# Masked softmax in a decoder layer: exponentials written in place in PSUM, normalised by VectorE instead of ScalarE

## The chip, the core and the metric

The kernel runs on one core of a Trainium2 chip. The metric is the device time of the whole kernel in microseconds, the median of several executions. TensorE (PE) multiplies and transposes, VectorE (DVE) and ScalarE (ACT) do the elementwise work and may read and write PSUM, GpSimd (POOL) works on SBUF alone, SyncE (SP) issues transfers.

## What is computed

A decoder layer on x of shape (4, 256, 256): masked self-attention with rotary embedding and a choice of key chunks, a cross-attention-like block, and a feed-forward layer with one expert per token. The part that matters here is the softmax of the self-attention, with 16 heads of size 128, for each of 4 batches:

```python
gate = jnp.einsum('bnhd,bshd->bhsn', kmean, q)
...
_, idx = jax.lax.top_k(gate, min(TOPK, N))
...
scores = jnp.einsum('bshd,bthd->bhst', q, k) * scale
scores = jnp.where(mask, scores, -jnp.inf)
probs = jax.nn.softmax(scores, axis=-1)
o = jnp.einsum('bhst,bthd->bshd', probs, v).reshape(B, S, N_HEADS * HEAD_DIM)
return o @ wo
```

## The kernel before

The self-attention runs as 32 steps: 4 batches b of 8 steps l, each step for two heads; v = 8 b + l numbers them through. The first and the last batch are written out, the two between are a hardware loop. No scheduler is involved: each engine has its own instruction list in the order of the code, and semaphores join them. Scores of a step lie in two of the four PSUM banks of `sc` (the even steps use banks 0 and 1 of them, the odd steps 2 and 3). The 256 query rows are two tiles of 128 partitions; because of causality the first needs 128 columns of keys and the second 256, so a head has 384 columns in its bank: columns 0 to 127 and 128 to 383.

One step v goes through the engines so:

- PE: `scores(v)` (lines 936 to 945), the projections of Q (and K) for a later step (`project`, lines 912 to 934), `transpose_probs(v - 1)` (lines 947 to 953: six transposes from `probs` in SBUF back into the score banks of step v - 1), `output(v - 2)` (line 972, adds to the layer's output), `weigh(v - 1)` (lines 955 to 963, values times transposed probabilities into the bank `ot`).
- DVE: `softmax_max` (lines 616 to 639: chunk choice, mask and row minimum; 14 instructions, the last ones on the score banks), cosine parts of the rotary embedding, `reciprocals` (line 643), `ot_lo(v - 1)` (line 647: the low part of the split of `ot`), chunk sums, and then the work of the batch before, `post_dve`, a different piece in each l (layer norm, cross-attention, expert choice), and in the first batch the low parts of the weights (line 530).
- ACT: the rotated halves of the projections (`halves`, lines 377 and 378), the copy of the transposed probabilities to SBUF (line 422), four exponentials (lines 427 and 429), `product_hi` (line 371: the high part of `ot` of step v - 1), four copies with a scale that normalise `probs` in SBUF (lines 443 and 444), and pieces of the batch before (`post_act`).
- POOL: the rest of the rotary embedding (lines 284 and 287) and 32 multiplications of the expert weights (line 322).

The exponentials read the scores in PSUM and write `probs` in SBUF, with row sums as accumulator outputs; so they wait (line 424) until the transposes of the step before have read `probs`. PE needs `oT_lo(v - 1)` for `output(v - 1)` and `weigh(v)`, both one step later. In step l = 7 a transposition of `post` into `ot` (line 1052) also waits for it.

Of the kernel before, what the change touches and what calls it, by code (L numbers as in the profile page):

```python
# [5 lines left out]
B, S, H = 4, 256, 256  # L6
# [5 lines left out]
P = 128  # L12
# [27 lines left out]
def program(nc, x, ctxT, smask, kmask, wq, wk, wv, wo, xw, ffw, ffscale, masks, tables, consts, causal, out, scratch):  # L40
# [15 lines left out]
    with ExitStack() as ctx:  # L56
# [28 lines left out]
        probs, pT = pp[:, 0:2], pp[:, 2:4]  # L85
# [120 lines left out]
        def need(eng, s, n):  # L206

            if not isinstance(n, int) or n > 0:
                eng.wait_ge(s, n)
# [151 lines left out]
        def _(act):  # L361
# [41 lines left out]
            def body(b, first, last):  # L403
                for l in range(STEPS):
# [16 lines left out]
                        qq = (l - 1) % 2  # L421
                        nc.scalar.activation(pT[:, :, :], sc[:, 2 * qq:2 * qq + 2, 0:384], ACT.Copy).then_inc(probsT_ready, 1)  # L422
                    act.wait_ge(row_min_ready, v + 1)
                    need(act, probsT_in_bank, v)
                    q = l % 2
                    for h in range(2):
                        nc.scalar.activation(probs[:, h, 0:P], sc[:, 2 * q + h, 0:P], ACT.Exp, bias=nm[q][:, h:h + 1],  # L427
                                             scale=-1.0, accum_out=sums[q][:, h:h + 1])
                        last_i = nc.scalar.activation(probs[:, h, P:384], sc[:, 2 * q + h, P:384], ACT.Exp,  # L429
                                                      bias=nm[q][:, 2 + h:3 + h], scale=-1.0, accum_out=sums[q][:, 2 + h:3 + h])  # L430
                    last_i.then_inc(exp_ready, 1)

                    def product_hi():

                        act.wait_ge(product_in_bank, v)
                        need(act, output_added, v - 1)
                        copy_ot(oT_hi[:, :, :].rearrange("p k s -> p (k s)"), oT_hi_ready)

                    if not (first and l == 0) and not (last and l == 7):
                        product_hi()  # L440
                    act.wait_ge(recips_ready, v + 1)
                    for h in range(2):
                        nc.scalar.activation(probs[:, h, 0:P], probs[:, h, 0:P], ACT.Copy, scale=rsum[q][:, h:h + 1])
                        last_i = nc.scalar.activation(probs[:, h, P:384], probs[:, h, P:384], ACT.Copy, scale=rsum[q][:, 2 + h:3 + h])  # L444
                    last_i.then_inc(probs_ready, 1)
                    if last and l == 7:
                        product_hi()
                    if first and l in LATE_HI:
                        split_hi(LATE_HI[l])
# [49 lines left out]
        def _(dve):  # L499
# [140 lines left out]

            def reciprocals(v, l):
                dve.wait_ge(exp_ready, v + 1)
                nc.vector.reciprocal(rsum[l % 2], sums[l % 2]).then_inc(recips_ready, 1)  # L643

            def ot_lo(v1):
                dve.wait_ge(oT_hi_ready, v1 + 1)
# [531 lines left out]
```

## Time and profile before

| | |
|---|---|
| median of 3 executions | 388.66 us (386.99 to 389.46) |
| span of the profiled execution | 386.7 us |
| PE busy, instructions | 313.8 us (81%), 2029 |
| DVE busy, instructions | 244.9 us (63%), 846 |
| ACT busy, instructions | 226.0 us (58%), 617 |
| POOL busy, instructions | 187.2 us (48%), 184 |
| attention steps | from about 25 to 302 us of the span |
| granted PE clock, mean | 0.931 of full speed |

The times of the trace are microseconds from the span's start. An instruction's row names the line of the kernel, and in brackets, where there is one, the idle time of the engine just before it and whose end stopped that idle time. All `tensor_tensor` instructions of DVE carry the line of their helper, 501, so they are told apart by what they write: `oT_lo`, `kt`, `qs`. ACT's exponentials have a second row each, the read of the accumulator.

### The profile page before, as it was taken

What the parts mean: (1) busy time and instruction counts of PE and PEld (TensorE: products, weight loads), DVE (VectorE), ACT (ScalarE), POOL (GpSimd) and SP (SyncE); (2) the same over time, 40 slices, a digit from 0 to 9 for tenths busy, and PEclk for the clock granted to TensorE, in tenths of its full rate; (3) what the DMA queues carried; (4) which work ended last, traced back from release to release, by engine and by line L of the source; (5) the groups of instructions that cost most, each with busy time, mean ns of one, the idle gap of its engine ahead of it and who ended that gap; (6) DMA issues with size and microseconds to landing.
All of it is one profiled execution on the core that took longest, in us unless ns stands there. A gap on an engine that the chain in (4) does not pass through costs nothing.

```text
span 386.7 us, 6916 instructions
## 1 busy us (share of the span) xinstructions
PE 313.8 (81%) x2029; PEld 275.2 (71%) x2031; DVE 244.9 (63%) x846; ACT 226.0 (58%) x617; POOL 187.2 (48%) x184
## 2 busy tenths in 40 slices
PE   1997898699999798999979899997978233289990
PEld 0766787699888687988878798986867123168880
DVE  3567778765567687576768768685764538065560
ACT  3677878578686859768685976868566010120000
POOL 4446475555368636555864655586440013500034
PEclk9999999899999899999989999998989855699997
DMA  7993000680000000000000000000000000320002
GB/s 254 384 413 119 0 2 0 207 325 17 0 2 3 1 0 3 0 0 0 0 0 0 0 2 0 3 0 3 0 0 3 0 0 28 109 90 0 0 27 81
DMA packets 6250, 20.04 MB, mean 52 GB/s; under 512 B 784, under 2 KB 3024, under 8 KB 5200
## 3 DMA queue, kind: packets, MB, share of 16 engines
q1 hardware_dynamic: 4336, 15.75, 11.1%
q0 software_dynamic: 1040, 2.95, 2.1%
q10 hardware_dynamic: 848, 1.03, 0.8%
q8 instruction: 12, 0.20, 0.2%
q14 instruction: 14, 0.11, 0.1%
HBM read 17.60 MB, written 2.13 MB: 51 GB/s over the span
## 4 chain that ended last, share of the span: by engine, by line
PE 36%; DVE 28%; ACT 16%; issue 11%; POOL 5%; DMA 2%; DVEq 1%; ACTq 0%; POOLq 0%
PE banks L1107 9%; PE banks L926 5%; PE banks L961 4%; ACT pp L429 4%; ACT oT_hi L371 3%; PE banks L972 3%; DVE post L544 3%; ACT pp L427 3%; DVE banks L637 3%; DVE small L633 3%; PE banks L932 2%; PE banks L943 2%; DVE oT_lo L501 2%; PE banks L962 2%; DVE small L536 2%
## 5 line engine op out<-in xcount | busy, mean ns | idle before, releaser
L284 POOL TENSOR_TENSOR qs<-qs,tab_sb 128x512 f32<-128x512 f32 (+1 forms) x48 | 53.7, 1118 | 44.9 <-ACT qs L378 44.9
L961 PE MATMUL banks<-pp,values 128*128 128x256 f32 x128 | 42.9, 419 | 13.9 <-ACT pp L422 12.6
L287 POOL TENSOR_TENSOR qs<-qs 128x512 f32<-128x512 f32 x32 | 41.6, 1301 | 18.4 <-DVE qs L501 15.1
L322 POOL TENSOR_TENSOR experts<-experts,ffn_sb 128x512 f32<-128x512 f32 (+1 forms) x32 | 44.9, 1405 | 2.1 <-DVE ffn_sb L501 2.1
L377 ACT ACTIVATE qs<-banks 64x512 f32<-64x512 f32 (+1 forms) x48 | 25.1, 523 | 34.0 <-PE banks L926 28.1
L943 PE MATMUL banks<-kt,qs 128*128 128x264 f32 x128 | 43.6, 423 | 0.0
L972 PE MATMUL banks<-w_hi,oT_hi 128*128 128x256 f32 x128 | 39.0, 305 | 1.9 <-DVE oT_lo L501 1.9
L427 ACT ACTIVATE pp<-banks,small 128x128 f32<-128x128 f32 x64 | 23.5, 367 | 22.8 <-DVE small L637 22.3
L972 PE MATMUL banks<-w_lo,oT_hi 128*128 128x256 f32 x128 | 36.1, 282 | 0.0
L972 PE MATMUL banks<-w_hi,oT_lo 128*128 128x256 f32 x128 | 35.8, 280 | 0.0
L1107 PE MATMUL banks<-experts,pp 128*128 x156 | 34.4, 380 | 0.8 <-DVE pp L840 0.8
L961 PEld LDWEIGHTS banks<-pp,values 128*128 128x128 f32 x128 | 20.1, 197 | 18.9 <-ACT pp L422 16.1
L501 DVE TENSOR_TENSOR oT_lo<-banks,oT_hi 128x512 fp32r<-128x512 f32 x32 | 22.1, 691 | 17.9 <-ACT oT_hi L371 17.9
L1107 PEld LDWEIGHTS banks<-experts,pp 128*128 128x128 f32 x156 | 29.3, 190 | 5.1 <-issue 1.3
L444 ACT ACTIVATE pp<-pp,small 128x256 f32<-128x256 f32 x64 | 32.5, 509 | 0.0
L952 PE MATMUL banks<-con_all,pp 128*128 128x128 f32 x192 | 28.0, 284 | 5.5 <-ACT pp L444 5.5
L643 DVE RECIPROCAL small<-small 128x4 f32<-128x4 f32 x32 | 5.7, 178 | 40.1 <-ACT pp L429 40.1
L429 ACT ACTIVATE pp<-banks,small 128x256 f32<-128x256 f32 x64 | 30.4, 475 | 0.0
L637 DVE CUSTOM_DVE_ANT_1 banks<-banks,small 128x256 f32<-128x256 f32 x64 | 26.1, 449 | 5.8 <-DVE small L633 5.8
L962 PEld LDWEIGHTS banks<-pp,values 128*128 128x128 f32 x128 | 25.9, 203 | 4.0
L926 PE MATMUL banks<-xnT_hi,w_hi 128*128 128x256 f32 x128 | 27.8, 299 | 0.6 <-issue 0.6
L276 POOL TENSOR_TENSOR small<-small,con_all 128x2 f32<-128x2 f32 x12 | 2.3, 195 | 53.1 <-DVE small L539 53.1
(165 smaller groups left out, 885.1 us busy)
## 6 DMA issues: line engine op xcount, KB each, us to landing
experts<-in_masks_dram SPq DMA_DIRECT2D x8, 1024.0 KB, 5.9
experts<-in_wq_dram SPq DMA_DIRECT2D x4, 512.0 KB, 13.4
experts<-in_wo_dram SPq DMA_DIRECT2D x4, 512.0 KB, 12.9
rows<-in_x_dram SPq DMA_DIRECT2D x1, 768.0 KB, 14.5
xscore<-scratch_rows SPq DMA_DIRECT2D x2, 264.0 KB, 3.6
xscore<-scratch_rows ACTq DMA_DIRECT2D x2, 264.0 KB, 3.9
experts<-in_wk_dram SPq DMA_DIRECT2D x1, 512.0 KB, 4.4
tab_sb<-in_tables_dram SPq DMA_DIRECT2D x1, 512.0 KB, 8.5
```

The lines of the kernel that those rows point to most:

```text
L284: nc.gpsimd.tensor_tensor(sw, sw, (sin_sb if width == 1 else sinq_sb)[:, :].unsqueeze(1).to_broadcast([P, width, S]), ALU.mult).then_inc(s ...
L287: nc.gpsimd.tensor_tensor(dst, dst, sw, ALU.add).then_inc(rotation_done, 1)
L322: nc.gpsimd.tensor_tensor(e_ap, e_ap, tern_flat, ALU.mult).then_inc(experts_ready, 1)
L427: nc.scalar.activation(probs[:, h, 0:P], sc[:, 2 * q + h, 0:P], ACT.Exp, bias=nm[q][:, h:h + 1], scale=-1.0, accum_out=sums[q][:, h:h + 1])
L429: last_i = nc.scalar.activation(probs[:, h, P:384], sc[:, 2 * q + h, P:384], ACT.Exp, bias=nm[q][:, 2 + h:3 + h], scale=-1.0, accum_out=su ...
L637: i = nc.vector.tensor_tensor_reduce(out=view, in0=view, in1=selb[:, h].unsqueeze(2).to_broadcast([P, NCH, CHUNK]), scale=1.0, scalar=3.0e ...
L926: i = mm(proj[:, bk, h * S:(h + 1) * S], w(f"Q{g}", a)[:, kc * 512 + hh * D:kc * 512 + (hh + 1) * D], (xnT_hi if c == 0 else xnT_lo)[:, kc ...
L943: mm(bk[:, P:P + S + NCH], qt[:, q, h, P:S], kt[:, g % 2, :], start=True, stop=False)
L961: mm(ot[:, h * S:(h + 1) * S], values[:, 0, g * D:(g + 1) * D], pT[:, h, 0:S], start=True, stop=False)
L962: i = mm(ot[:, h * S + P:(h + 1) * S], values[:, 1, g * D:(g + 1) * D], pT[:, h, S:384], start=False, stop=True)
L972: i = mm(y[:, t, :], (oT_hi, oT_lo)[a][:, h, t * P:(t + 1) * P], w(f"O{l // 2}", c)[:, hh * H:(hh + 1) * H], start=(l == 0 and h == 0 and ...
L1107: i = mm(sums_flat[:, bass.ds(cols[k], H)], stage_x[:, k, kc, :], experts[:, bass.ds(exs[k], 1), kc, :].rearrange("p a n -> p (a n)"), sta ...
```

## The change

The four exponentials of a step write back into the score banks they read, and no longer wait for the transposes of the step before. The four ScalarE copies that normalised `probs` are gone. In their place `reciprocals` on VectorE goes on, behind the reciprocal, with two `tensor_tensor` multiplications that read the exponentials in PSUM, take the reciprocal row sums as a second input that is broadcast along the columns, and write the normalised `probs` in SBUF. Each multiplication covers both heads: 2 x 128 columns and 2 x 256 columns. The wait for the transposes of the step before now stands ahead of them on VectorE. In the very last step `product_hi` of ScalarE, which stood behind the normalisation there, follows the exponentials.

```diff
                     act.wait_ge(row_min_ready, v + 1)
-                    need(act, probsT_in_bank, v)
                     q = l % 2
                     for h in range(2):
-                        nc.scalar.activation(probs[:, h, 0:P], sc[:, 2 * q + h, 0:P], ACT.Exp, bias=nm[q][:, h:h + 1],
+                        nc.scalar.activation(sc[:, 2 * q + h, 0:P], sc[:, 2 * q + h, 0:P], ACT.Exp, bias=nm[q][:, h:h + 1],
                                              scale=-1.0, accum_out=sums[q][:, h:h + 1])
-                        last_i = nc.scalar.activation(probs[:, h, P:384], sc[:, 2 * q + h, P:384], ACT.Exp,
+                        last_i = nc.scalar.activation(sc[:, 2 * q + h, P:384], sc[:, 2 * q + h, P:384], ACT.Exp,
                                                       bias=nm[q][:, 2 + h:3 + h], scale=-1.0, accum_out=sums[q][:, 2 + h:3 + h])
                     last_i.then_inc(exp_ready, 1)
...
-                    if not (first and l == 0) and not (last and l == 7):
-                        product_hi()
-                    act.wait_ge(recips_ready, v + 1)
-                    for h in range(2):
-                        nc.scalar.activation(probs[:, h, 0:P], probs[:, h, 0:P], ACT.Copy, scale=rsum[q][:, h:h + 1])
-                        last_i = nc.scalar.activation(probs[:, h, P:384], probs[:, h, P:384], ACT.Copy, scale=rsum[q][:, 2 + h:3 + h])
-                    last_i.then_inc(probs_ready, 1)
-                    if last and l == 7:
+                    if not (first and l == 0):
                         product_hi()
...
             def reciprocals(v, l):
                 dve.wait_ge(exp_ready, v + 1)
-                nc.vector.reciprocal(rsum[l % 2], sums[l % 2]).then_inc(recips_ready, 1)
+                q = l % 2
+                nc.vector.reciprocal(rsum[q], sums[q]).then_inc(recips_ready, 1)
+                need(dve, probsT_in_bank, v)
+                dve.wait_ge(recips_ready, v + 1)
+                tt(probs[:, :, 0:P], sc[:, 2 * q:2 * q + 2, 0:P], rsum[q][:, 0:2].unsqueeze(2).to_broadcast([P, 2, P]), ALU.mult)
+                tt(probs[:, :, P:384], sc[:, 2 * q:2 * q + 2, P:384], rsum[q][:, 2:4].unsqueeze(2).to_broadcast([P, 2, S]), ALU.mult).then_inc(probs_ready, 1)
```

VectorE, in the step l = 2 of the loop, from the reciprocal on (`pp` is the tile that `probs` is a part of, `banks` is all of PSUM). Before:

```order
L643 RECIPROCAL small<-small 128x4
L501 TENSOR_TENSOR oT_lo<-banks,oT_hi 128x512
L574 REGISTER_ALU
L575 TENSOR_REDUCE kt<-kt 128x8
L544 TENSOR_SCALAR post<-rows,small 128x256 x2
```

The same step after the change (line numbers are those of the changed kernel: 636 is the reciprocal, 493 the `tensor_tensor` helper, 567 the chunk sums, 536 the layer norm):

```order
L636 RECIPROCAL small<-small 128x4
L493 TENSOR_TENSOR pp<-banks,small 128x2x128
L493 TENSOR_TENSOR pp<-banks,small 128x2x256
L493 TENSOR_TENSOR oT_lo<-banks,oT_hi 128x512
L566 REGISTER_ALU
L567 TENSOR_REDUCE kt<-kt 128x8
L536 TENSOR_SCALAR post<-rows,small 128x256 x2
```

The two multiplications have come between the reciprocal and the low part of `ot`, and all that follows on VectorE stands behind them.

ScalarE, from the exponentials to the next step's halves, in a step of the first batch. Before:

```order
L427 ACTIVATE pp,small<-banks,small 128x128 [waits probsT_in_bank,row_min_ready]
L429 ACTIVATE pp,small<-banks,small 128x256
L427 ACTIVATE pp,small<-banks,small 128x128
L429 ACTIVATE pp,small<-banks,small 128x256
L371 ACTIVATE oT_hi<-banks 128x512 [waits output_added,product_in_bank]
L443 ACTIVATE pp<-pp,small 128x128 [waits recips_ready]
L444 ACTIVATE pp<-pp,small 128x256
L443 ACTIVATE pp<-pp,small 128x128
L444 ACTIVATE pp<-pp,small 128x256
```

After:

```order
L426 ACTIVATE banks,small<-banks,small 128x128 [waits row_min_ready]
L428 ACTIVATE banks,small<-banks,small 128x256
L426 ACTIVATE banks,small<-banks,small 128x128
L428 ACTIVATE banks,small<-banks,small 128x256
L371 ACTIVATE oT_hi<-banks 128x512 [waits output_added,product_in_bank]
L377 ACTIVATE qs<-banks 64x256 [waits rotation_done,proj_filled]
```

The four copies behind the high part of `ot` are gone, and the halves of the next projection follow it directly.

## Rows read from the trace of the kernel before

**Rows 1.** The page's first part: busy time, share of the span, instructions
```profile
PE 313.8 (81%) x2029; PEld 275.2 (71%) x2031; DVE 244.9 (63%) x846; ACT 226.0 (58%) x617; POOL 187.2 (48%) x184
```

**Rows 2.** The chain of work that ended last, shares of the span by engine
```profile
PE 36%; DVE 28%; ACT 16%; issue 11%; POOL 5%; DMA 2%; DVEq 1%; ACTq 0%; POOLq 0%
```

**Rows 3.** Waits, longest first: who waited for whom: total us, times, longest us
```profile
DVE small L643 <- ACT pp L429: 40.1, 32, 1.8
...
ACT pp L427 <- DVE small L637: 22.3, 15, 2.7
...
DVE oT_lo L501 <- ACT oT_hi L371: 17.9, 32, 2.0
...
DVE banks L637 <- DVE small L633: 5.8, 32, 0.2
...
PE banks L952 <- ACT pp L444: 5.5, 7, 2.5
```

**Rows 4.** Timeline, step l = 2 of third batch: start, us, engine, line, operation, [idle before]
```profile
180.68 0.23 DVE L626 MAX8 small<-small 128x8 f32<-128x8 f32 x2
...
180.94 0.17 DVE L629 COPY small<-small 128x6 f32<-128x6 f32 x1
...
183.07 0.42 DVE L501 TENSOR_TENSOR kt<-banks,tab_sb 128x256 f32<-128x256 f32 x1
...
183.41 0.68 DVE L501 TENSOR_TENSOR qs<-banks,tab_sb 128x512 f32<-128x512 f32 x1
...
184.88 0.60 ACT L371 ACTIVATE oT_hi<-banks 128x512 fp32r<-128x512 f32 x1
...
185.00 0.18 DVE L643 RECIPROCAL small<-small 128x4 f32<-128x4 f32 x1 [0.91 <-ACT pp L429]
...
185.51 0.69 DVE L501 TENSOR_TENSOR oT_lo<-banks,oT_hi 128x512 fp32r<-128x512 f32 x1 [0.33 <-ACT oT_hi L371]
...
186.12 0.41 DVE L575 TENSOR_REDUCE kt<-kt 128x8 f32<-128x256 f32 x1
...
186.35 0.50 ACT L444 ACTIVATE pp<-pp,small 128x256 f32<-128x256 f32 x1
```

**Rows 5.** Timeline, second batch to third (from 165 us): who waited for DVE or `oT_hi`
```profile
150.31 0.37 ACT L427 ACTIVATE pp<-banks,small 128x128 f32<-128x128 f32 x1 [0.61 <-DVE small L637]
...
153.39 0.63 PE L880 MATMUL banks<-con_all,post 128*128 128x128 f32 x4 [0.34 <-DVE oT_lo L501]
...
160.32 0.69 DVE L501 TENSOR_TENSOR oT_lo<-banks,oT_hi 128x512 fp32r<-128x512 f32 x1 [0.72 <-ACT oT_hi L371]
...
177.80 0.69 DVE L501 TENSOR_TENSOR oT_lo<-banks,oT_hi 128x512 fp32r<-128x512 f32 x1 [0.50 <-ACT oT_hi L371]
...
196.08 0.51 ACT L461 ACTIVATE post<-post,small 128x256 f32<-128x256 f32 x1 [0.18 <-DVE small L731]
...
203.51 0.69 DVE L501 TENSOR_TENSOR oT_lo<-banks,oT_hi 128x512 fp32r<-128x512 f32 x1 [1.45 <-ACT oT_hi L371]
```

**Rows 6.** Groups of instructions: line, form, count | busy us, mean ns | idle before
```profile
L637 DVE CUSTOM_DVE_ANT_1 banks<-banks,small 128x256 f32<-128x256 f32 x64 | 26.1, 449 | 5.8 <-DVE small L633 5.8
...
L444 ACT ACTIVATE pp<-pp,small 128x256 f32<-128x256 f32 x64 | 32.5, 509 | 0.0
...
L429 ACT ACTIVATE pp<-banks,small 128x256 f32<-128x256 f32 x64 | 30.4, 475 | 0.0
...
L633 DVE SCALAR_TENSOR_TENSOR small<-small,con_all 128x14 f32<-128x14 f32 x32 | 13.5, 423 | 1.1
```

**Rows 7.** Timeline, first batch, step l = 5: PE waits for the layer norm
```profile
71.21 1.12 PE L880 MATMUL banks<-con_all,xnrow 128*128 128x128 f32 x4 [3.32 <-DVE xnrow L544]
```

**Rows 8.** Timeline, last step (v = 31) and the first output after it
```profile
294.38 0.40 ACT L443 ACTIVATE pp<-pp,small 128x128 f32<-128x128 f32 x1 [0.24 <-DVE small L643]
...
295.78 0.57 ACT L371 ACTIVATE oT_hi<-banks 128x512 fp32r<-128x512 f32 x1
...
297.22 0.36 PE L972 MATMUL banks<-w_hi,oT_hi 128*128 128x256 f32 x1 [0.42 <-DVE oT_lo L501]
```

## The prediction

> **What bounds the kernel now.** I read the page's busy shares first. PE leads with 81%, DVE has 63% and ACT 58% [rows 1], so ACT, which the change relieves, is not the busiest engine, and DVE, which it loads, has room on average. The chain that ended last says whether that room can be used: 36% of it runs on PE, 28% on DVE and 16% on ACT [rows 2]. No engine is the bound; the three take turns. The waits show the turns: DVE stands still in front of each of its 32 reciprocals for ACT's exponentials, 40.1 us in total (1.25 us each, the longest 1.8), and in front of each `oT_lo` for ACT's `oT_hi`, 17.9 us; ACT stands still in front of its exponentials for DVE's row minima, 22.3 us in 15 steps. PE waits for the normalised `probs` only 5.5 us, in 7 steps [rows 3]. So in about half the steps there is a ring: DVE's minimum releases ACT's exponentials, these release DVE's reciprocal and `oT_lo`, and behind those stands all that DVE must do before the next minimum. In the other steps PE's own stream sets the pace. I then went through the timeline step by step to see which kind each step is.
>
> **One step in detail** is the step l = 2 of the third batch [rows 4]. The reciprocal starts at 185.00, `oT_lo` at 185.51 (0.33 us of it waiting for `oT_hi`, which began at 184.88), and the last scaled copy of ACT ends at 186.85. Of these copies only DVE's part is on the ring: DVE does not wait for them at all. Their removal is worth something only to PE's transposes and to what stands behind them on ACT.
>
> **The cost on DVE.** The new instructions lie between the reciprocal and `oT_lo`.
> - Reciprocal, 0.18 us [rows 4].
> - The wait of the first multiplication for it. Where one DVE instruction waits for the one before, 0.03 us pass (MAX8 ends at 180.91, COPY starts at 180.94) [rows 4]; in front of line 637 it is 5.8 us over 32, 0.18 us [rows 3]. I take 0.03, since line 637 has a sequencer instruction between; 0.18 is the upper bound. The second wait, for the transposes of the step before, costs nothing: ACT's copy of those transposes stood before the exponentials in ACT's list and still does.
> - The multiplication of 2 x 128 columns from PSUM. The cosine part of K, 256 columns from PSUM, starts 0.34 us before the next instruction (183.07, 183.41) [rows 4].
> - That of 2 x 256 columns. `oT_lo`, 512 columns from PSUM, is followed after 0.61 us (185.51, 186.12) [rows 4]. The row sums are read broadcast; line 637 does that too, and takes 449 ns for 256 columns against the 0.42 us of the cosine part [rows 4, 6], 0.03 us at most more for each.
>
> So `oT_lo` starts 0.18 + 0.03 + 0.34 + 0.60 = 1.15 us after the reciprocal. In a usual step it started 0.49 us after it (0.18 + 0.31 us of waiting; 0.51 in rows 4). `oT_hi` ends by then, because nothing in front of it has changed. The net cost is **0.66 us per step on the ring**, less where `oT_hi` was late anyway.
>
> **Which steps pay** (batches counted from 0; the third is batch 2).
> - l = 5 and 6: the exponentials of l = 6 start at 150.31 the moment DVE's minimum ends, ACT having idled 0.61 us, and at 153.39 PE's transposition of `post` waits for `oT_lo` [rows 5]. Both steps pay in full, 1.32.
> - l = 7: `oT_lo` waited 0.72 us [rows 5], so it stood 0.90 us behind its reciprocal; the rest is 0.25. It goes by the expert choice of DVE and ACT's exponentials of line 470 to ACT's halves, its copy of the transposes and PE's `weigh`, so it pays.
> - l = 0: PE's projections of V give slack; nothing.
> - l = 1: `oT_lo` waited 0.50 [rows 5], so 1.15 - 0.68 = 0.47, passed on by the residual and layer norm to the next minimum.
> - l = 2: 0.66, and l = 3: 0.66; there the sum reaches ACT's line 461 at 196.08, which waits for DVE [rows 5], then the halves, the copy and `weigh`.
> - l = 4: `oT_lo` waited 1.45 us for PE's `weigh` and ACT [rows 5], longer than the new work; nothing.
>
> That is 1.32 + 0.25 + 0.47 + 0.66 + 0.66 = 3.36 us per turn of eight steps. Of the 32 steps:
> - First batch, steps 0 to 4: DVE also splits the weights there, and PE ends by waiting 3.32 us for DVE's layer norm at 71.21 [rows 7]. Step 0 has no `oT_lo`, so it pays nearly the whole 1.15 (1.05, the next instruction having overlapped the reciprocal); then 0.66, 0.49, 0.66, 0.66: together 3.5.
> - Steps 5 to 8 (77 to 105 us): no `post_dve`, DVE has slack and PE paces: 0.
> - Batch 1, l = 1 to 3: 1.8. Two whole turns to batch 3, l = 3: 6.7. Batch 3, l = 5 and 6: 1.3.
> - The last step gains: `oT_hi` stood behind the four copies (294.38 to 295.78), and PE's output at 297.22 waited for its low part [rows 8]. Now it follows PE's `weigh` at once, about 0.9 us earlier: -0.9.
>
> Sum: 3.5 + 1.8 + 6.7 + 1.3 - 0.9 = **+12.4 us** on a span of 386.7, 399.1. The median of the runs lies 2.0 us above that span, which I add again: **401.1 us**.
>
> **What ACT's relief gives.** Four copies, about 1.5 us a step (185.37 to 186.85), 48 us of busy time. `probs` is complete 0.18 + 0.03 + 0.34 + 0.68 = 1.23 us after the reciprocal instead of 1.85 [rows 4], so PE's transposes may start 0.6 us earlier where they waited. But those waits lie in steps where the end comes by DVE's ring, so I count them at nothing. With the ring longer they would not reappear.
>
> **The exponentials into PSUM.** No row shows ACT writing PSUM. On the reading side, 256 columns take 475 ns from PSUM (line 429, and it has an accumulator) against 509 ns from SBUF (line 444) [rows 6]: 0.03 us. If writing gains as much, four exponentials gain 0.13 us in a step. I take zero, because what releases DVE is the accumulator's read behind the last exponential, which starts before that exponential's write has ended. 0.13 us is the other bound; for a loss I take the same.
>
> **Rivals.**
> - *Shorter exponentials.* The mechanism just named, 0.13 us in each of the 23 steps whose exponentials are on the ring: -3.0 us, 398.1. The Trainium skill bears on it: ScalarE: Activation LUTs, section "Step-by-step: what each stage is for", says that ScalarE reaches a PSUM destination with less latency than one in SBUF. No row here shows the write; by that rule this rival would hold.
> - *Nothing absorbed.* Every step pays 0.66: 32 x 0.66 = 21 us, 409.8. It needs the PE-paced steps to have less than 0.66 us of slack; the longest waits of 1.8 us in front of the reciprocal speak against it [rows 3].
> - *Hidden.* DVE's 40.1 + 17.9 us of waiting [rows 3] swallow the 32 x 1.15 us: 388.7. It fails if the waits are for ACT's exponentials, which themselves wait for DVE; the 22.3 us say so.
> - *Faster.* ACT was the late one: PE's 5.5 us in front of the transposes go, and DVE's part costs nothing: 383.2. It decides if the multiplications together took less than the 0.31 us that DVE waits for `oT_hi` anyway. The nearest rows say three times as much.
>
> **Contention for DVE.** Line 633 works on 14 columns and has a mean of 423 ns, 13.5 us in 32 [rows 6], far more than the 0.17 us of line 629 in rows 4. Something stops it now and then, and it is on the ring; when DVE's work shifts against POOL's, these stalls may grow or shrink. I put 4 us on either side for it. With it and with 0.15 us more in 23 steps for the wait (3.4 us), the forecast's own range is about 396 to 406.
>
> **Chances.** Forecast 0.64, shorter exponentials 0.16, nothing absorbed 0.07, hidden 0.08, faster 0.05. Leaving out 2 in 10, the last three, gives 395 to 406. Measurements of this kernel tell about 1% from no change (384.8 to 392.5): faster 0.05, same 0.09, slower 0.86.
>
> **What would show it.** After the change DVE should have 64 more `tensor_tensor` of about 0.42 and 0.68 us, some 35 us more busy time, ACT some 50 us less, with no lines 443 and 444. `oT_lo` should start about 1.15 us after its reciprocal, hardly waiting for `oT_hi`; ACT should wait longer and more often for the minima. The time from the reciprocal of l = 5 to that of the next batch should grow by 3.4 us. The forecast is wrong if the multiplications take clearly longer or shorter from PSUM, if the exponentials change, or if the steps that I called PE-paced turn into DVE-paced ones.

## The result

| | before | changed |
|---|---|---|
| median us | 387.8 (386.5 to 389.5) | 405.5 (400.3 to 408.1) |
| ratio, 95% interval | | 1.033 (1.025 to 1.041) |
| the same, changed kernel run a second time | | 1.039 (1.030 to 1.048) |

The change makes the kernel slower by 3 to 4%, 12 to 15 us. The first ratio leaves out the changed kernel's two longest executions of four, 407.9 and 408.1 us, in one of which its first profile fell (span 406.3 us). Where times are compared below I use the profile of the second run, `changed_again`, with a span of 400.8 us, 14.1 more than the 386.7 of before.

Its page, first part:

```profile
span 400.8 us, 6852 instructions
...
PE 315.5 (79%) x2029; PEld 278.1 (69%) x2031; DVE 269.0 (67%) x910; ACT 182.4 (45%) x489; POOL 186.6 (47%) x184
```

Against [rows 1] ACT has lost 44 us of busy time and 128 instructions, DVE has gained 24 us and 64 instructions, and PE has gained 1.7 us. The busy sum fell, and the time rose.

The waits, as in [rows 3] (who waited for whom, total us, times, longest us):

```profile
DVE small L636 <- ACT banks L428: 39.7, 32, 2.2
...
ACT banks L426 <- DVE small L629: 38.9, 18, 3.5
ACT qs L377 <- PE banks L923: 37.1, 22, 4.3
...
PE banks L877 <- DVE oT_lo L493: 9.3, 3, 3.7
```

DVE waits for the exponentials as long as before (39.7 against 40.1). ACT now waits 38.9 us for the minima instead of 22.3: its relief has turned into waiting for DVE. The last row is new in size: PE waits 9.3 us in three places, the transposition of `post` at l = 7 of each of the batches 1 to 3. In [rows 5] one such wait was 0.34.

The step l = 5 of batch 1 in the timeline, and the groups of the new work:

```profile
147.53 0.61 ACT L371 ACTIVATE oT_hi<-banks 128x512 fp32r<-128x512 f32 x1
147.68 0.18 DVE L636 RECIPROCAL small<-small 128x4 f32<-128x4 f32 x1 [0.65 <-ACT banks L428]
147.97 1.02 DVE L493 TENSOR_TENSOR pp<-banks,small 128x256 f32<-128x256 f32 x2
148.16 0.38 ACT L377 ACTIVATE qs<-banks 64x256 f32<-64x256 f32 x1
...
148.91 0.68 DVE L493 TENSOR_TENSOR oT_lo<-banks,oT_hi 128x512 fp32r<-128x512 f32 x1
```
```profile
L428 ACT ACTIVATE banks<-banks,small 128x256 f32<-128x256 f32 x64 | 28.7, 449 | 0.0
...
L493 DVE TENSOR_TENSOR oT_lo<-banks,oT_hi 128x512 fp32r<-128x512 f32 x32 | 21.8, 682 | 4.1 <-ACT oT_hi L371 4.1
...
L493 DVE TENSOR_TENSOR pp<-banks,small 128x512 f32<-128x512 f32 x32 | 21.8, 680 | 0.0
...
L493 DVE TENSOR_TENSOR pp<-banks,small 128x256 f32<-128x256 f32 x32 | 13.6, 424 | 3.5
```

`oT_lo` starts 1.23 us after the reciprocal, where [rows 4] had 0.51, and hardly waits for `oT_hi` any more: 4.1 us in all, where [rows 3] had 17.9.

**Where the 14.1 us lie.** The 32 reciprocals cut both executions into the same pieces:

| piece | before | changed | difference | predicted |
|---|---|---|---|---|
| start to the first reciprocal | 31.2 | 30.1 | -1.1 | 0 |
| batch 0, to l = 5 | 44.9 | 45.9 | +0.9 | +3.5 |
| from there to batch 1, l = 0 | 22.7 | 23.5 | +0.8 | 0 |
| to batch 1, l = 5 | 46.2 | 48.2 | +2.0 | +1.8 |
| turn from l = 5 to l = 5, first | 68.5 | 73.2 | +4.7 | +3.4 |
| turn to batch 3, l = 5 | 67.2 | 69.7 | +2.5 | +3.4 |
| to the last reciprocal | 13.4 | 15.3 | +1.9 | +1.3 |
| after the last reciprocal | 92.5 | 94.9 | +2.4 | -0.9 |

The first piece varies between 29.8 and 31.5 us over the profiles of all the kernels below, so its -1.1 says nothing of the change.

**A second cost, from the clock.** The two turns differ, 4.7 against 2.5, though the instructions are the same. Of these 2.2 us, 1.5 lie between the reciprocals of l = 6 and l = 7. The other 0.7 lie between those of l = 4 and l = 5, +0.12 in the first turn and -0.58 in the second, where the kernel before took 10.87 us and other profiles with its VectorE list 10.15 to 10.6; that part is scatter. The stretches from one reciprocal to the next show the 1.5 (busy us of each engine, then the granted PE clock as a share of full speed): the first two rows are l = 5 to 6 and l = 6 to 7 of batch 1, the next two the same of batch 2, the last l = 6 to 7 of batch 3.

```profile
147.68:155.16 7.48, 6.61 (x49) 5.73 (x47) 6.06 (x23) 4.97 (x15) 4.09 (x5) 1.00 0.01 2
155.16:164.80 9.64, 7.59 (x50) 7.51 (x51) 5.38 (x21) 4.66 (x13) 5.68 (x6) 0.82 0.00 1
220.92:228.40 7.48, 6.64 (x49) 5.75 (x47) 6.06 (x23) 4.98 (x15) 4.10 (x5) 1.00 0.00 0
228.40:236.50 8.10, 6.05 (x50) 5.97 (x51) 5.37 (x22) 4.66 (x13) 5.49 (x5) 1.00 0.00 0
298.95:305.87 6.92, 4.87 (x23) 4.90 (x24) 4.18 (x20) 3.48 (x11) 0.00 (x0) 0.64 0.01 2
```

With the clock at 1.00 the stretch from l = 6 to l = 7 takes 8.10 us, with a mean of 0.82 it takes 9.64. In front of the slow matmuls stands PE's wait for `oT_lo`, and the same matmuls are slower in one turn than in the other:

```profile
157.21 0.83 PE L877 MATMUL banks<-con_all,post 128*128 128x128 f32 x4 [2.79 <-DVE oT_lo L493]
...
158.27 0.63 PE L923 MATMUL banks<-xnT_lo,w_hi 128*128 128x256 f32 x2
...
230.45 0.63 PE L877 MATMUL banks<-con_all,post 128*128 128x128 f32 x4 [2.77 <-DVE oT_lo L493]
...
231.15 0.40 PE L923 MATMUL banks<-xnT_lo,w_hi 128*128 128x256 f32 x2
```

0.63 against 0.40 us: PE ran part of the first stretch at 1.2 GHz instead of 2.4. A wait of 2.8 us is followed by that in one place of two here. In the first profile of the changed kernel it was so in both turns: after waits of 2.78 and 2.63 us the stretch took 10.41 and 9.86 us at a clock of 0.67 and 0.68. So the half clock followed three waits of four. The wait grew from 0.34 to 2.8 us for two reasons. The transposition starts 2.05 us after the reciprocal of l = 6 instead of 1.33 (152.06 to 153.39 before, 155.16 to 157.21 now), 0.7 us for the new work; and PE arrives 1.7 us earlier against that reciprocal. Of the 1.7 us, 0.4 come from that reciprocal itself, which is later by the longer stretch before it (7.48 us against 7.04), and 1.3 from ACT's relief: its copy of the transposed probabilities, for which PE's `weigh` waits, starts 2.57 us after the reciprocal of l = 5 instead of 3.86. Before (reciprocal at 145.02) and changed (147.68):

```profile
148.88 0.81 ACT L422 ACTIVATE pp<-banks 128x768 f32<-128x768 f32 x1
...
150.25 0.81 ACT L422 ACTIVATE pp<-banks 128x768 f32<-128x768 f32 x1
```

### The profile page after: what moved, and what is told of

Its sections match the earlier page's. It is cut to its first block, busy times and chain, and to the rows that moved or that the text cites. A ratio compares the mean times of both kernels' runs of the same rounds, so it can differ in the third digit from the quotient of the medians.

```text
span 406.3 us, 6852 instructions
## 1 busy us (share of the span) xinstructions
PE 321.7 (79%) x2029; PEld 284.3 (70%) x2031; DVE 269.0 (66%) x910; ACT 182.6 (45%) x489; POOL 185.7 (46%) x184
## 3 DMA queue, kind: packets, MB, share of 16 engines
q10 hardware_dynamic: 848, 1.03, 0.8%
## 4 chain that ended last, share of the span: by engine, by line
PE 35%; DVE 33%; ACT 14%; issue 10%; POOL 4%; DMA 2%; DVEq 1%; ACTq 0%; POOLq 0%
PE banks L1104 8%; PE banks L923 5%; ACT banks L428 5%; DVE pp L493 4%; DVE oT_lo L493 4%; PE banks L969 3%; ACT banks L426 3%; PE banks L958 3%; DVE banks L629 3%; DVE post L536 3%; DVE small L625 2%; PE banks L929 2%; PE banks L940 2%; DVE w_lo L522 2%; ACT pp L422 2%
## 5 line engine op out<-in xcount | busy, mean ns | idle before, releaser
L322 POOL TENSOR_TENSOR experts<-experts,ffn_sb 128x512 f32<-128x512 f32 (+1 forms) x32 | 41.8, 1308 | 2.4 <-DMA experts<-in_masks_dram 2.4
L969 PE MATMUL banks<-w_hi,oT_hi 128*128 128x256 f32 x128 | 40.6, 317 | 2.4 <-DVE oT_lo L493 2.4
L426 ACT ACTIVATE banks<-banks,small 128x128 f32<-128x128 f32 x64 | 21.8, 341 | 38.9 <-DVE small L629 38.6
L969 PE MATMUL banks<-w_hi,oT_lo 128*128 128x256 f32 x128 | 37.6, 294 | 0.0
L493 DVE TENSOR_TENSOR pp<-banks,small 128x256 f32<-128x256 f32 x64 | 32.7, 552 | 3.5
L958 PEld LDWEIGHTS banks<-pp,values 128*128 128x128 f32 x128 | 20.4, 200 | 19.0 <-ACT pp L422 16.1
L949 PEld LDWEIGHTS banks<-con_all,pp 128*128 128x128 f32 x192 | 24.0, 153 | 7.2 <-DVE pp L493 7.2
L428 ACT ACTIVATE banks<-banks,small 128x256 f32<-128x256 f32 x64 | 28.7, 448 | 0.0
L969 PEld LDWEIGHTS banks<-w_hi,oT_hi 128*128 128x128 f32 x128 | 26.4, 206 | 2.9 <-ACT oT_hi L371 2.7
L422 ACT ACTIVATE pp<-banks 128x768 f32<-128x768 f32 x31 | 25.2, 813 | 7.0 <-PE banks L949 6.4
## 6 DMA issues: line engine op xcount, KB each, us to landing
experts<-in_wq_dram SPq DMA_DIRECT2D x4, 512.0 KB, 12.8
rows<-in_x_dram SPq DMA_DIRECT2D x1, 768.0 KB, 13.4
```

Source lines behind the costliest of these rows:

```text
L322: nc.gpsimd.tensor_tensor(e_ap, e_ap, tern_flat, ALU.mult).then_inc(experts_ready, 1)
L426: nc.scalar.activation(sc[:, 2 * q + h, 0:P], sc[:, 2 * q + h, 0:P], ACT.Exp, bias=nm[q][:, h:h + 1], scale=-1.0, accum_out=sums[q][:, h:h ...
L428: last_i = nc.scalar.activation(sc[:, 2 * q + h, P:384], sc[:, 2 * q + h, P:384], ACT.Exp, bias=nm[q][:, 2 + h:3 + h], scale=-1.0, accum_o ...
L493: return nc.vector.tensor_tensor(out_, a, b_, op)
L949: i = nc.tensor.transpose(sc[:, 2 * q + h, n * P:(n + 1) * P], probs[:, h, n * P:(n + 1) * P], id_sb[:, :])
L958: mm(ot[:, h * S:(h + 1) * S], values[:, 0, g * D:(g + 1) * D], pT[:, h, 0:S], start=True, stop=False)
```

## The experiments

Two theories. The **ring**: what counts is how much DVE does between the exponentials and the next row minimum, and the change adds 0.7 us there. The **clock**: on top of this, PE's longer waits at l = 7 bring the half clock. The rivals of the prediction are tested with them: shorter exponentials, and a cost of the PSUM operands.

### The exponentials alone

```diff
-                        nc.scalar.activation(probs[:, h, 0:P], probs[:, h, 0:P], ACT.Copy, scale=rsum[q][:, h:h + 1])
+                        nc.scalar.activation(probs[:, h, 0:P], sc[:, 2 * q + h, 0:P], ACT.Copy, scale=rsum[q][:, h:h + 1])
```

The same for the other 256 columns, and the exponentials write `sc` as in the change.

> The kernel before with one part of the change alone: the exponentials are written into the score banks, and the four ScalarE copies normalise from PSUM into probs. The ring theory (the change costs what VectorE's two multiplications add between the exponentials and the next row minimum) expects no change: 386 to 390 us, reciprocals 1.7 us after the start of the exponentials as before. The theory that a PSUM destination shortens the stretch of the four exponentials expects 0.13 us less per step on the ring, 384 to 386 us. If writing PSUM were the cause of the slowdown, it would be near 400 us.

Ratio 0.9985 (0.994 to 1.003), median 387.8 against 388.5 of before. This half of the change costs nothing. Each exponential's own row is 26 ns shorter in the changed kernel (449 against 475 of [rows 6]), but from the first exponential's start to the reciprocal's it is 1.75 us in both (145.93 to 147.68 there, 143.27 to 145.02 in the kernel before), because the accumulator reads start at the same distance. So the rival of shorter exponentials falls. In this run the stretches l = 5 to 6 are 6.92 and 6.90 us instead of 7.04; I have not traced these 0.1 us.

### The multiplications alone, in SBUF

```diff
+                tt(probs[:, :, 0:P], probs[:, :, 0:P], rsum[q][:, 0:2].unsqueeze(2).to_broadcast([P, 2, P]), ALU.mult)
+                tt(probs[:, :, P:384], probs[:, :, P:384], rsum[q][:, 2:4].unsqueeze(2).to_broadcast([P, 2, S]), ALU.mult).then_inc(probs_ready, 1)
```

> The kernel before with the other part of the change alone: the exponentials go to probs in SBUF as before (with their wait for the transposes), and VectorE's two multiplications work in SBUF in place. The ring theory expects nearly the changed kernel's time, 398 to 406 us, since the two multiplications cost VectorE the same 0.94 us a step; if the PSUM source were the cost, it would lie near 390 us.

Ratio 1.086 (1.080 to 1.092), 421.5 us: 33 us slower than before, more than twice the price of the change. The expectation was wrong in size. The groups say where:

```profile
L494 DVE TENSOR_TENSOR pp<-pp,small 128x512 f32<-128x512 f32 x32 | 42.2, 1318 | 0.0
...
L494 DVE TENSOR_TENSOR pp<-pp,small 128x256 f32<-128x256 f32 x32 | 29.1, 911 | 1.1
```

The same multiplications take 1318 and 911 ns, against 680 and 424 with the exponentials in PSUM. The shortest of them is 424 ns, so the SBUF operands are not slow as such. Where POOL works at the same time, they are. The time of a pair of them in two steps:

```profile
164.34 2.26 DVE L494 TENSOR_TENSOR pp<-pp,small 128x256 f32<-128x256 f32 x2
164.79 1.26 POOL L287 TENSOR_TENSOR qs<-qs 128x512 f32<-128x512 f32 x1
...
321.63 1.03 DVE L494 TENSOR_TENSOR pp<-pp,small 128x256 f32<-128x256 f32 x2
```

The pair takes 2.26 us beside POOL's addition, and 1.03 us at 321.63, where POOL has no more rotary work. The other pairs agree: 30 of the 32 overlap an instruction of POOL and take 1.97 to 3.05 us, the two that overlap none take 1.03. With the exponentials in PSUM all 32 take 1.02 us, whatever POOL does. The run with less of POOL's work, its multiplications of the expert weights left out, tests it:

```diff
-                    nc.gpsimd.tensor_tensor(e_ap, e_ap, tern_flat, ALU.mult).then_inc(experts_ready, 1)
+                    pool.sem_inc(experts_ready, 1)
```

> The run in which VectorE normalises in SBUF, with GpSimd's 32 multiplications of the expert weights left out (the experts are then applied without the ternary weights). If the SBUF multiplications were slow (911 and 1318 ns against 425 and 680 from PSUM) because GpSimd works in SBUF at the same time, these means fall clearly, though not to the PSUM values, since the rotary work of GpSimd remains: to 600 to 750 and 900 to 1100 ns, and the time by 5 us or more below 421. If the SBUF source is slow by itself, the means stay.

```profile
L494 DVE TENSOR_TENSOR pp<-pp,small 128x512 f32<-128x512 f32 x32 | 33.8, 1055 | 0.0
L494 DVE TENSOR_TENSOR pp<-pp,small 128x256 f32<-128x256 f32 x32 | 18.4, 575 | 1.1
```

404.6 us instead of 421.5, and the means fall from 1318 and 911 to 1055 and 575 ns. Here 15 pairs overlap POOL by less than 0.1 us, and each of them takes 1.03 us. So the two halves of the change belong together: exponentials in PSUM take VectorE's multiplications out of POOL's way. The Trainium skill, Perfetto Trace Analysis, section "Optimizing Scalar/DVE Operations", says that GpSimd and VectorE share an SBUF read port; the rows agree, and those with PSUM as the large operand (424 and 680 ns, varying by a few ns) show the other side of it.

### The order on VectorE

```diff
                 nc.vector.reciprocal(rsum[q], sums[q]).then_inc(recips_ready, 1)
+
+            def normalise(v, l):
+                q = l % 2
...
                     if not (first and l == 0):
                         ot_lo(v - 1)
+                    normalise(v, l)
```

The two multiplications stand in `normalise`, behind `oT_lo`.

> The changed kernel with the two multiplications moved behind oT_lo on VectorE; the work between the exponentials and the next minimum is the same. The ring alone expects 1 us less only where TensorE waits for oT_lo at l = 7 (three places), so 2 to 3 us less than the changed kernel, near 399 us. The clock theory (TensorE's long wait for oT_lo at l = 7 is followed by a stretch at half clock, 2 to 4 us each in both turns of the loop) expects the waits there to fall by 1 us, the clock from 230 us on to stay at 1.0 in those stretches, and 6 to 9 us less than the profiled changed kernel, near 397 us.

Ratio 1.030 (1.021 to 1.039), 400.9 us. The totals of this run and of the changed kernel are not clear of each other; the stretches are. From l = 6 to l = 7 it takes 7.36 us in both turns, as before the change, with a PE wait of 1.35 us and the clock at 1.00, instead of 9.64 and 8.10. What is saved there is lost elsewhere: l = 7 to l = 0 takes 9.6 us instead of 9.0, and l = 1 to 2 8.82 instead of 8.43. The work of DVE on the ring is the same, and so, within the scatter, is the price, as the ring theory says. The 2 to 3 us that the ring alone was to give at l = 7 did not show in the total, nor did the 6 to 9 us of the clock theory.

### PE kept busy in its wait

```diff
+                    if not first and not last and l == 7:
+                        need(pe, proj_read_by_act, use(b, 7, "Q") - 1)
+                        need(pe, proj_read_by_dve, dve_seen(use(b, 7, "Q"), b, 7, "Q"))
+                        for _ in range(20):
+                            mm(proj[:, bank(7, "Q"), 0:S], w("Q0", 0)[:, 0:P], xnT_hi[:, 0, :], start=True, stop=True)
                     if not first and l == 7:
                         post_pe(b - 1, 6, v - 1)
```

> The changed kernel with 20 matmuls of 256 columns more (into the projection bank, overwritten afterwards) ahead of TensorE's wait for oT_lo at l = 7, in the two turns of the loop; about 2.4 us of work in a wait of 2.7. The ring alone expects no change or up to 1 us more, 400 to 406 us. The clock theory expects the granted clock behind the wait at 1.0 instead of 0.67 and the time from the reciprocal of l = 6 to that of l = 7 at 8 us instead of 10.4: 4 to 6 us less than the profiled changed kernel.

```profile
154.84 2.63 PE L1011 MATMUL banks<-xnT_hi,w_hi 128*128 128x256 f32 x20
157.65 0.63 PE L877 MATMUL banks<-con_all,post 128*128 128x128 f32 x4 [0.17 <-DVE oT_lo L493]
```

The filler takes the wait's place, the clock stays at 1.00 behind it, and the stretch l = 6 to 7 takes 8.10 us in both turns: exactly the value of the changed kernel's undisturbed turn. So 1.5 us of the first turn there are the clock's. The total does not show it (1.032, 1.023 to 1.042; 401.9 us). The profiled execution was the longest of the four, 406.1 us, and its part after the last reciprocal took 99.5 us instead of 94.9. Of these 4.6 us, 2.2 lie in the first expert matmuls, at the lower clock (the first four take 2.06 us instead of 1.12), and 1.3 in one DMA transfer, the read of `scratch_rows`, which took 4.36 us instead of 3.01. Neither stands where the filler was put; what sets them off I did not find.

### The projections ahead of the waiting transposition

```diff
-                    if not first and l == 7:
-                        post_pe(b - 1, 6, v - 1)
...
                     projections()
-                    if last and l == 7:
+                    if not first and l == 7:
+                        post_pe(b - 1, 6, v - 1)
                         transpose_probs(v - 1, (l - 1) % 2)
-                    if not first and l == 7:
                         post_pe(b - 1, 7, v - 1)
...
-                    if not (first and l == 0) and not (last and l == 7):
+                    if not (first and l == 0) and not (not first and l == 7):
                         transpose_probs(v - 1, (l - 1) % 2)
```

> The changed kernel with TensorE's list changed at l = 7 (batches 1 to 3): the projections come ahead of the transposition that waits for oT_lo, and the transposes of probs come between it and the expert logits. TensorE then has 1.7 us of work in its wait. The ring alone expects 1 us less per turn at most, 2 to 3 us in all. The clock theory expects the wait at 1 us, no stretch below 0.9 behind it, and 5 to 8 us less than the profiled changed kernel: 396 to 400 us.

Ratio 1.026 (1.015 to 1.037), 397.9 us; the profiled execution, with a span of 394.1, was the shortest of four. PE's waits are 1.3, 1.3 and 1.0 us, the clock in both turns is 1.00, l = 6 to 7 takes 7.0 us, and what follows the last reciprocal is 92.6 us as before the change, not 94.9. Of the 14.1 us of the profiled change about half are gone; by the intervals the gain on the changed kernel is not settled. The same list in the kernel before:

> The kernel before with the same change of TensorE's list at l = 7 as in the run on the changed kernel. TensorE waits only 0.34 us there before, and the projections (1.7 us) no longer stand behind the transposition but ahead of it. Both theories expect little: 386 to 390 us. A gain of over 2 us would say that this wait already cost the kernel before something.

Ratio 0.997 (0.992 to 1.002): nothing that can be told, as expected. In this kernel PE had only 0.34 us of waiting there to fill.

### The same delay in two places

Three additions of 512 columns in SBUF between the reciprocal and `oT_lo`, in the kernel before, at l = 6 and at l = 2:

```diff
                     reciprocals(v, l)
+                    if not first and l == 6:
+                        for k_ in range(3):
+                            tt(junk[:, k_, :], xnrow[:, :, :].rearrange("p t n -> p (t n)"), xnrow[:, :, :].rearrange("p t n -> p (t n)"), ALU.add)
```

> The kernel before with three additions of 512 columns (1.8 us, into a spare tile) on VectorE between the reciprocal and oT_lo of l = 6, in batches 1 to 3; they lengthen TensorE's wait for oT_lo at l = 7 from 0.3 to about 1.8 us. The ring alone expects 1.5 us for each of three places: 4.5 us more, 392 us. The clock theory expects a lower granted clock in the stretch behind if a wait of 1.8 us is enough, and then 2 to 3 us more for each: up to 400 us.

> The kernel before with the same three additions at l = 2, where TensorE has projections and outputs to do meanwhile and does not wait for oT_lo. The ring expects 1.5 us for each of three places, 4.5 us more, 392 us, and the clock theory the same, since the granted clock stays at 1.0 there. A clearly smaller price than at l = 6 speaks for the clock, the same price against it.

Beside POOL the additions took more than twice what I expected, and nearly the same in both places. First l = 6, then l = 2:

```profile
152.30 0.18 DVE L644 RECIPROCAL small<-small 128x4 f32<-128x4 f32 x1 [0.91 <-ACT pp L430]
152.39 4.32 DVE L502 TENSOR_TENSOR junk<-xnrow 128x512 f32<-128x512 f32 x3
...
156.64 0.68 DVE L502 TENSOR_TENSOR oT_lo<-banks,oT_hi 128x512 fp32r<-128x512 f32 x1
...
157.46 1.08 PE L884 MATMUL banks<-con_all,post 128*128 128x128 f32 x4 [4.18 <-DVE oT_lo L502]
```
```profile
114.55 0.18 DVE L644 RECIPROCAL small<-small 128x4 f32<-128x4 f32 x1 [0.91 <-ACT pp L430]
114.64 4.36 DVE L502 TENSOR_TENSOR junk<-xnrow 128x512 f32<-128x512 f32 x3
...
118.92 0.68 DVE L502 TENSOR_TENSOR oT_lo<-banks,oT_hi 128x512 fp32r<-128x512 f32 x1
```

`oT_lo` is 3.85 us later in both (4.34 and 4.37 us behind the reciprocal instead of 0.49 and 0.51). At l = 2 the step grows by 2.6 us each time (11.68 against 9.08 in batch 1) and nothing else follows. At l = 6 of batch 1 it grows by 6.8 us (14.17 against 7.36) and the next one by 1.2; in batch 2 by 6.0 and 1.0. The clock behind PE's wait of 4.18 us, with the same columns as above:

```profile
157.40:166.00 8.60, 8.54 (x41) 8.57 (x42) 3.21 (x17) 3.76 (x11) 3.36 (x3) 0.50 0.00 0
```

0.50 over 8.6 us, with PE busy all the time. A delay of one size costs 2.6 us where PE has other work, and 7 to 8 us where PE waits for it; the part of these above the 3.85 us of the delay, 3 to 4 us, is more than a wait alone can cost, and the clock was low just there (0.50, and 0.59 over the 8.3 us behind the wait in batch 2). In batch 3 the additions at l = 6 have no rotary work of POOL beside them and take 1.86 us. PE waits only 0.36 us there, the clock stays at 1.00, and the stretch grows by 1.0 us:

```profile
303.06 1.86 DVE L502 TENSOR_TENSOR junk<-xnrow 128x512 f32<-128x512 f32 x3
```

By time, l = 6 gave 1.037 (1.031 to 1.043) and l = 2 1.020 (1.011 to 1.028).

### Half the work

One head by DVE, the other by ACT:

```diff
...
+                tt(probs[:, 0, 0:P], sc[:, 2 * q, 0:P], rsum[q][:, 0:1].to_broadcast([P, P]), ALU.mult)
+                tt(probs[:, 0, P:384], sc[:, 2 * q, P:384], rsum[q][:, 2:3].to_broadcast([P, S]), ALU.mult).then_inc(probs_ready, 1)
...
+                    nc.scalar.activation(probs[:, 1, 0:P], sc[:, 2 * q + 1, 0:P], ACT.Copy, scale=rsum[q][:, 1:2])
+                    nc.scalar.activation(probs[:, 1, P:384], sc[:, 2 * q + 1, P:384], ACT.Copy, scale=rsum[q][:, 3:4]).then_inc(probs2_ready, 1)
```

> The changed kernel with the work shared: VectorE normalises one head (128 and 256 columns), ScalarE the other, from PSUM into probs, behind oT_hi. VectorE's part shrinks from 0.94 to about 0.34 + 0.2 us... that is, some 0.6 us between the reciprocal and oT_lo, against 0.31 us that it waits for oT_hi anyway. The ring expects 0.3 us a step instead of 0.75, thus less than half the changed kernel's price, and shorter waits at l = 7: 390 to 394 us.

Ratio 1.018 (1.010 to 1.026), 396.9 us, above the expected 390 to 394. The ring behaves as said: the first turn costs 1.0 us more than before (69.52 against 68.54), where the changed kernel's costs 3.2 without the clock's share (4.7 - 1.5), and the second 0.5 where that costs 2.5. From the first reciprocal to the last it is 3.3 us, where the changed kernel pays 12.8. But at l = 7 of the last batch PE waits 3.49 us, and behind the last reciprocal 98.2 us follow instead of 92.5. Following the chain through these 5.7 us: 1.5 lie before the end of the last output matmuls, behind that wait; 1.4 in the DMA read of `scratch_rows`, 4.44 us instead of 3.03; and 2.6 in the first expert matmuls, with the clock at 0.50. That part is why the total missed, and only some of it is the clock's.

### The changed kernel again

> The changed kernel itself once more, for a profile of another execution. If the half clock behind TensorE's wait at l = 7 belongs to the kernel, both turns of the loop show 0.7 or so between the reciprocals of l = 6 and l = 7 and 9.5 to 10.5 us there again, with 400 to 406 us in all; if it was an accident of the profiled execution, these steps take about 8 us and the total is near 398.

402.6 us, ratio 1.039. Neither alternative was right as it stood: one turn shows the low clock (9.64 us), the other does not (8.10). The profile is the one read above.

### A version from what was learned

ACT normalises, reading the exponentials from PSUM; PE's list at l = 7 as above; in the very last step alone DVE normalises, and `oT_hi` follows the exponentials:

```diff
                 nc.vector.reciprocal(rsum[l % 2], sums[l % 2]).then_inc(recips_ready, 1)
+                if isinstance(v, int) and v == B * STEPS - 1:
+                    q = l % 2
+                    dve.wait_ge(probsT_in_bank, v)
+                    dve.wait_ge(recips_ready, v + 1)
...
```

> The kernel before with three things: exponentials in the score banks and ScalarE's copies reading from there, TensorE's list at l = 7 with the projections ahead of the transposition of post, and in the very last step alone VectorE's two multiplications, with oT_hi right behind the exponentials. The ring theory expects 0.1 us a step from the first at l = 5 and 6, 0.1 us a turn from the second and 0.9 us from the third: 385 to 388 us, some 0.3 to 0.8% less than before.

Ratio 0.992 (0.988 to 0.996), median 386.3 us against 390.8 of before beside it: 0.8% faster than the kernel before, and clear of it. In its profile, the shortest of twelve executions, the part behind the last reciprocal is 91.5 us, 1.0 less than before, as the 0.9 us of the term said. How the rest divides between the three things was not tested.

## Why the prediction was right, and where not

- **No engine is the bound; DVE and ACT take turns.** Shown. With DVE's work in the ring halved, a turn's price fell from 3.2 to 1.0 us, and that of all steps from 12.8 to 3.3; with ACT relieved, ACT only waited longer for the minima.
- **The cost on DVE.** The two multiplications took 424 and 680 ns and advance by 0.94 us, as the nearest rows said; the broadcast operand cost nothing. The wait of the first for the reciprocal was 0.11 us (147.86 to 147.97), where I took 0.03 with 0.18 as the bound. So 0.74 us per step instead of 0.66.
- **Which steps pay.** By stretches of the undisturbed second turn (l = 5 to 6, 6 to 7 and so on): +0.44, +0.73, +0.33, 0.0, +0.55, +0.25, +0.74, against 0.66, 0.66, 0.25, 0, 0.47, 0.66, 0.66. The eighth, l = 4 to 5, was called free; it changed by +0.12 in the first turn and by -0.58 in the second, the scatter named above. The sum of the seven is 3.0, a little below the 3.36, though each step's new work was 0.08 us dearer. The largest gap, 0.25 for 0.66, lies behind l = 2, where the layer norm's two instructions, between the chunk sums and the next scores, took 1.52 us instead of 1.97. Before, then changed:

```profile
186.44 1.97 DVE L544 TENSOR_SCALAR post<-rows,small 128x256 f32 x2
...
193.38 1.52 DVE L536 TENSOR_SCALAR post<-rows,small 128x256 f32 x2
```

- **Contention.** I put 4 us on either side and took nothing; it was a gain. DVE's small operations on `small` lost part of their stalls:

```profile
L625 DVE SCALAR_TENSOR_TENSOR small<-small,con_all 128x14 f32<-128x14 f32 x32 | 11.7, 366 | 1.1
L621 DVE COPY small<-small 128x6 f32<-128x6 f32 x32 | 9.0, 282 | 1.3
```

  13.5 us of [rows 6] became 11.7, and the copy, 11.8 before, 9.0. DVE's busy time rose by 24 us and not by the 35 that I expected of the multiplications. These two rows are 4.6 us of the difference. Another 5 are an error of my sum: the two multiplications' rows overlap each other and the next one, 1.10 us of rows for 0.94 us of advance in each of 32 steps, and the page counts overlapping time once.
- **Batch 0: one of the two terms that failed most**, "together 3.5". It cost 0.9. I added the ring's price for each of its steps as if nothing else moved. By steps it was -0.44, +0.12, +0.39, +0.61 and +0.26, against 1.05, 0.66, 0.49, 0.66 and 0.66. In step 0 the new work did cost what I said: the chunk sums start 1.16 us after the reciprocal instead of 0.10. But behind them the first scaling of the expert weights takes 0.72 us less, the copy of line 629 with the wait behind it 0.57 less, and line 633 with its wait 0.35 less. Before, then changed:

```profile
31.28 0.39 DVE L575 TENSOR_REDUCE kt<-kt 128x8 f32<-128x256 f32 x1
31.59 1.15 DVE L605 TENSOR_SCALAR ffn_sb<-ffn_sb 128x512 f32<-128x512 f32 x1
...
31.29 0.41 DVE L567 TENSOR_REDUCE kt<-kt 128x8 f32<-128x256 f32 x1
31.61 0.42 DVE L597 TENSOR_SCALAR ffn_sb<-ffn_sb 128x512 f32<-128x512 f32 x1
```

  In the kernel before this scaling ran beside POOL's addition of line 287 (31.16 to 32.44); in the changed kernel that addition ended at 31.46, beside the multiplications from PSUM. The contention of the prediction was real, and its sign in this step was a gain of 1.5 us, which the sum had at zero. Of the other four steps I have not traced the difference.
- **"The last step gains", -0.9: wrong in the changed kernel**, the other term that failed. The part behind the last reciprocal cost 2.4 us more. `oT_hi` did follow the exponentials in ACT's list, but it waited 3.24 us for PE's `weigh`, which ran late and at a clock of 0.64:

```profile
301.00 1.09 PE L877 MATMUL banks<-con_all,post 128*128 128x128 f32 x4 [3.71 <-DVE oT_lo L493]
...
309.07 0.60 ACT L371 ACTIVATE oT_hi<-banks 128x512 fp32r<-128x512 f32 x1 [3.24 <-PE banks L959]
```

  In the combined version, where PE does not wait so long, the gain is there. In the run with the projections ahead, with a wait of 1.0 us, PE's next output started 0.6 us earlier after the last reciprocal than before the change, but the whole part was not shorter (92.6 us).
- **ACT's relief, counted "at nothing": wrong in sign.** It brought PE to the transposition of `post` 1.3 us earlier against DVE, over half of the growth of PE's wait, and the half clock followed that wait in some turns. With the wait filled or cut to 1.3 us, in three runs with two turns each, the clock stayed at 1.00 in all six; that ties the clock to the wait, while the share of ACT's relief in it is read from the rows and was not tested by itself. The prediction had no term for the clock. It was worth 1.5 us in one turn here, and the medians of both series, 405.5 and 402.6 us, lie above the 401.1 of the sum.
- **Rivals.** Shorter exponentials: the rows are shorter, the stretch is not. The Trainium skill's sentence (ScalarE: Activation LUTs, "Step-by-step: what each stage is for") that ScalarE reaches PSUM with less latency agrees with the rows, 449 against 475 ns; what releases DVE is the accumulator's read, and that did not move. Nothing absorbed (409.8 us), hidden (388.7) and faster (383.2) all failed: the step from l = 0 to 1 absorbed its share whole, those of the ring did not, and the multiplications took 0.94 us, three times the wait of 0.31 us that "faster" had to fit in.

The range held, though with 405.5 us near its upper end, and the forecast of +12.4 us lies inside the interval. But the closeness owes something to luck, to misses of opposite sign: 2.6 us too much in batch 0 and 3.3 too little at the end. Two small slips in the working: the steps that it lists as paying are 22, not 23, and the two allowances of 4 and 3.4 us, if both fell on one side, reach 408.5 and not 406.

## What to carry to other kernels

Before moving work from a less busy engine to a busier one, or the other way, ask which of the two stands in the ring of waits, and count what the receiving engine does between being released and releasing the next; busy shares do not tell. Give an engine that will wait something else first, TensorE above all: a delay of 3.85 us cost 2.6 us where it had other work and up to 8 where it waited. Putting the extra work behind the instruction that others wait for is not enough by itself: it cut PE's wait here from 2.8 to 1.35 us, but the work stayed in the ring and the total did not clearly fall. When VectorE takes over an elementwise operation in a kernel with a busy GpSimd, leave the large operand in PSUM if it is there.

## What the runs showed that I had not expected

- VectorE's `tensor_tensor` with its large source in SBUF took 911 and 1318 ns beside GpSimd's work, 424 and 680 ns with that source in PSUM; with a part of GpSimd's work taken away 575 and 1055. A pair of them that no GpSimd instruction overlapped took 1.03 us from SBUF, as from PSUM.
- Behind PE waits of 2.6 to 2.8 us the granted clock fell in three places of four; behind waits of 4.18 us it fell in both (0.50 over 8.6 us in the first); behind waits of 1.3 us it did not fall. At l = 7 of batch 3 the stretches with waits of 2.24 to 3.71 us all had a clock between 0.60 and 0.75. Length alone does not decide: with POOL's work taken away, a wait of 3.03 us was followed by a stretch at 1.00 and one of 3.39 us by a stretch at 0.84.
- Relieving ACT, whose four copies were off the ring, lengthened PE's wait at l = 7, and where the clock fell behind it the stretch took 1.5 us more.
